# Two attentions and two feed-forward layers: subtraction and queries on ScalarE, values by blocks, new line tables and orders

## The chip, the cores and the metric

One Trainium2 chip, all 8 of its cores. Each core computes one of the 8 rows of the batch by itself; no core waits for another. The metric is the device time of the slowest core, in microseconds (us). Within a core five engines run programs of their own: PE (TensorE), DVE (VectorE), ACT (ScalarE), POOL (GpSimd) and SP (SyncE, which here only issues transfers). They meet at semaphores.

## What is computed

For each row, x is 512 tokens of 256 features and the context 64 tokens. Cut to what matters:

```
x = x + xattn0(layernorm(x), ctx)     # 16 heads of 16, softmax(q k^T + bias[bucket(mem - token)]) v, wo
x = x + experts(layernorm(x))         # gate = max softmax(x router), output of the one best of 8 experts
x = x + xattn1(layernorm(x), ctx)     # 16 heads, biases on q, k, v, o; scores / 4
x = x + ffn(layernorm(x))             # relu(x @ (tern*scale).T + gate * x v^T fb^T u^T)^2 @ (tern*scale).T
tern = clip(round(w / scale), -1, 1)  # scale: mean |w| of a row, for w_fc (1024x256) and w_proj (256x1024)
```

## The kernel before

The 512 tokens are worked in two chunks of 256 (chunk 0 holds the last 256 tokens), features on 2 x 128 partitions. Each engine runs a list of pieces written out by hand in `PROGRAMS`: `s0/1` is the piece "scores of attention 0" for chunk 1. No scheduler stands behind it: an engine runs its list in order and waits where a piece's inputs are not there. `HOMES` names the PSUM bank of each piece's result, and a piece also waits until the last user of its bank has freed it. `WARM` says how many matmuls on a tile of zeros (`idle`, 128x512, line 1103) PE does ahead of a piece.

Pieces, in the order of the work: `bl` and `bk` make lines of the relative bias by matmul (line 1143 for all 16 heads in three bf16 parts, line 1153 a second set with the first part alone, for key maxima); ACT copies them (lines 639 and 648) and stores them to DRAM, and SP reads them back as Toeplitz tables, `bm` (line 417, into `bmax`) and `bt` (line 424, into `bst`). `sa` is a small product of the side path, `ka` keys, `x0` to `x3` transposes of the normalised x, `q` queries (ACT rounds them to bf16 in `qb`, line 589 or 593; DVE keeps float32 in `q32`, lines 890 and 893), `m` scores in bf16 whose maximum over keys is taken by DVE (line 904), `t` their transpose, copied by ACT (line 600), `va` values, `s` scores, `w` and `v` sums and weighted sums, `d` and `r` inverses of the sums, `o` output with the residual. In `m0/1` each of four score tiles is a matmul by the keys and one that adds `bmax` through an identity. Then `g` is the router, `h` and `b` the chosen expert's bias, `ea0` to `eb3` the expert products (6 matmuls of 512 columns each, 16 such pieces), gated by ACT and DVE and added up by POOL (line 503) and DVE (line 982). `es` and `et` sum |expert weights| on ACT (line 657), from which the scale of all expert weights follows (`a0`, `g0`, `f0`). `st` sums |w| of the last layer's weights on ACT; `yf`, `yg`, `yw`, `yx` scale and round them there (line 709, by adding and later taking off 1.5*2^23), and `tf`, `tg`, `tw`, `tx` on DVE subtract and clip from above (line 1033), then clip from below in place (line 1034). SP turns the clipped weights by DMA transposes (line 431), and those of the side path (`tu`, line 436). `ub` is POOL's work for the side path, `l` the side product, `c0` to `c3` the hidden layer, `pa`, `pb`, `ya`, `yb` its output.

Of the kernel before, what the change touches and what calls it, by code (L numbers as in the profile page):

```python
# [1510 lines left out]
```

## Time and profile before

| | us |
|---|---|
| median of 3 runs | 123.34 (122.96 to 124.15) |
| the profiled execution | 123.45 |
| its span on the slowest core, 3 | 121.7 |
| spans of the 8 cores | 117.4 to 121.7 |
| PE busy | 104.9 (86% of the span), 751 matmuls |
| DVE, ACT, POOL busy | 83.7, 67.5, 46.0 |

All times in the profile are of the core named and count from its first instruction; the time outside the span is 123.45 - 121.7 = 1.75 us. A group of matmuls is listed with the time at which it starts and its length; matmuls overlap at their ends. The granted clock is 1.00 at 2.4 GHz and 0.50 at 1.2 GHz. "Idle before" in square brackets is how long the engine had nothing, and what ended it.

### The profile page before, as it was taken

The page shows a single profiled execution, that of the slowest core. Times are in us where ns is not written, and L with a number is a line of the kernel's source. Part 1 is how long each engine was busy: PE and PEld are TensorE (multiplying, and loading weights), DVE is VectorE, ACT ScalarE, POOL GpSimd, SP SyncE. Part 2 cuts the span into 40 slices and gives each one's busy share as a digit, 9 for nine tenths or more (in the row PEclk, how much of TensorE's full clock was granted, in tenths as well). Part 3 has the DMA queues.
Part 4 walks back from the last instruction along what each step waited for, and adds up shares of the span by engine and source line. Part 5 has one row for each costly group of instructions (what it writes and reads, how often), then busy time and mean ns, then how long its engine had stood idle before and what let it go on. Part 6 is the DMA issues. An engine that isn't in the chain of part 4 may idle for free.

```text
span 121.7 us, 2195 instructions; the slowest of 8 cores (117.4 to 121.7 us)
## 1 busy us (share of the span) xinstructions
PE 104.9 (86%) x751; PEld 64.1 (53%) x751; DVE 83.7 (69%) x226; ACT 67.5 (55%) x141; POOL 46.0 (38%) x70
## 2 busy tenths in 40 slices
PE   5949987889996979999999987876888896999980
PEld 2324774443674656443444344642464475888870
DVE  1065803748448697796997797999686878458972
ACT  4007058853485599989862212755661427899600
POOL 8304060691000208019579602008900103778340
PEclk9995589999999999999999999999999999999999
DMA  2999966689980000000000000000443080300004
GB/s 50 213 356 309 291 213 120 65 190 304 323 345 32 5 0 3 0 0 0 0 5 0 0 0 3 3 0 5 86 92 80 15 76 0 86 5 0 0 23 150
DMA packets 9238, 10.49 MB, mean 86 GB/s; under 512 B 5720, under 2 KB 7820, under 8 KB 8844
## 3 DMA queue, kind: packets, MB, share of 16 engines
q1 hardware_dynamic: 9012, 10.07, 31.1%
q10 hardware_dynamic: 216, 0.28, 0.9%
q8 instruction: 6, 0.10, 0.3%
q14 instruction: 4, 0.03, 0.1%
HBM read 8.50 MB, written 0.55 MB: 74 GB/s over the span
## 4 chain that ended last, share of the span: by engine, by line
PE 62%; DVE 14%; ACT 10%; issue 6%; DMA 5%; DVEq 0%
PE ps_r L1109 12%; PE ps_tp L1109 6%; PE ps_pj L1109 6%; DMA con_s<-con 5%; PE ps_nd L1109 3%; ACT tfn L700 3%; PE ps_r L1285 3%; PE ps_at L1109 2%; PE ps_r L1421 2%; PE ps_r L1420 2%; ACT prob L609 2%; PE ps_r L1250 2%; DVE att L923 2%; DVE tfn L1034 2%; DVE x L982 1%
## 5 line engine op out<-in xcount | busy, mean ns | idle before, releaser
L476 POOL TENSOR_TENSOR rstd<-ve,neghalf 128x2 f32<-128x2 f32 x8 | 5.6, 696 | 36.5 <-DVE ve L867 36.5
L554 POOL TENSOR_TENSOR ew_s<-prob 128x512 f32<-128x512 f32 x7 | 8.8, 1261 | 3.4 <-ACT prob L723 3.3
L1066 DVE TENSOR_TENSOR ewl<-ew_s,ewh 128x512 f16<-128x512 f32 x8 | 7.8, 999 | 1.9 <-POOL ew_s L554 1.9
L1103 PE MATMUL ps_r<-idle 128*128 128x512 bf16 x19 | 7.7, 562 | 1.3 <-DVE idle L746 1.3
L486 POOL TENSOR_TENSOR kb<-kraw,con_s 128x512 bf16<-128x512 f32 x4 | 4.1, 1042 | 8.0 <-DVE kd L778 8.0
L874 DVE TENSOR_SCALAR xn<-x,mv,rstd 128x256 f32<-128x256 f32 x16 | 5.7, 401 | 1.3 <-POOL rstd L476 1.3
L1250 PE MATMUL ps_at<-q,kd 32*128 32x256 f32 x16 | 4.9, 397 | 1.0 <-issue 0.9
L1250 PE MATMUL ps_r<-q,kd 32*128 32x256 f32 x28 | 5.0, 400 | 0.7 <-ACT mT L600 0.7
L664 ACT ACTIVATE ewh<-ew_s,sc 128x1024 f16<-128x1024 f32 x4 | 4.6, 1143 | 1.7 <-DVE sc L827 1.7
L848 DVE SCALAR_TENSOR_TENSOR ewl<-ew_s,sc,ewh 128x1024 f16<-128x1024 f32 x4 | 5.1, 1280 | 0.4 <-ACT ewh L664 0.4
L1109 PE MATMUL ps_r<-ewh,xh 128*128 128x512 f16 x14 | 5.3, 380 | 0.0
L1109 PE MATMUL ps_r<-ewl,xh 128*128 128x512 f16 x14 | 5.3, 379 | 0.0
L1109 PE MATMUL ps_r<-ewh,xl 128*128 128x512 f16 x14 | 5.3, 379 | 0.0
L904 DVE TENSOR_REDUCE mx<-ps_r 128x8 bf16<-128x512 f32 x8 | 5.2, 682 | 0.1
L503 POOL TENSOR_TENSOR x<-x,num 128x512 f32<-128x512 f32 x2 | 2.5, 1272 | 7.3 <-ACT att L683 7.3
L1103 PEld LDWEIGHTS ps_r<-idle 128*128 128x128 bf16 x19 | 2.3, 131 | 5.5 <-issue 4.0
L729 ACT ACTIVATE ewh<-prob 128x512 f16<-128x512 f32 x8 | 5.1, 632 | 0.3
L1421 PE MATMUL ps_r<-xl,tfc 128*128 128x256 f16 x20 | 4.9, 272 | 0.0
L1420 PE MATMUL ps_r<-xh,tfc 128*128 128x256 f16 x20 | 4.9, 272 | 0.0
L624 ACT ACTIVATE den<-ps_r 128x256 f32<-128x256 f32 x3 | 1.2, 385 | 6.5 <-PE ps_r L1285 6.5
L904 DVE TENSOR_REDUCE mx<-ps_at 128x8 bf16<-128x512 f32 x2 | 1.4, 685 | 4.9 <-PE ps_at L1109 4.9
L639 ACT ACTIVATE klines<-ps_r 4x448 bf16<-4x448 f32 x1 | 1.2, 1158 | 6.4 <-PE ps_r L1153 6.4
(383 smaller groups left out, 349.6 us busy)
## 6 DMA issues: line engine op xcount, KB each, us to landing
ew_s<-ew SPq DMA_DIRECT2D x1, 2048.0 KB, 12.4
wvo_s<-wvo SPq DMA_DIRECT2D x2, 512.0 KB, 14.1
wfc_s<-wfc SPq DMA_DIRECT2D x1, 1024.0 KB, 10.9
wp_s<-wp SPq DMA_DIRECT2D x1, 1024.0 KB, 14.3
bst<-token_lines SPq DMA_DIRECT2D x2, 320.0 KB, 6.8
x<-x SPq DMA_DIRECT2D x2, 256.0 KB, 6.2
wkq_s<-wkq SPq DMA_DIRECT2D x1, 512.0 KB, 8.8
out<-x SPq DMA_DIRECT2D x4, 128.0 KB, 1.7
```

What stands on the lines that cost most here:

```text
L476: pool.tensor_tensor(rstd[n][:, tiles(c)], ve[n][:, tiles(c)], neghalf[:, tiles(c)], ALU.pow).then_inc(ln_rstd[n], 1)
L554: pool.tensor_tensor(sq[:, ms, cols(c)], relu[:, ms, cols(c)], relu[:, ms, cols(c)], ALU.mult).then_inc(sq_ready[j][c], 1)
L729: act.activation(rh[:, ms, cols(c)], relu[:, ms, cols(c)], ACT.Square).then_inc(rh_ready[j][c], 1)
L848: dve.scalar_tensor_tensor(ewl[:, :, EP[ep]], ew_s[:, :, EP[ep]], sc[:, G_MOE, C_EW:C_EW + 1], ewh[:, :, EP[ep]], ALU.mult, ALU.subtract). ...
L874: dve.tensor_scalar(xn[n][:, i], xs[n][:, i], mv[n][:, i, 0:1], rstd[n][:, i:i + 1], ALU.subtract, ALU.mult).then_inc(xn_ready[n], 1)
L904: dve.tensor_reduce(mx[l][:, first_tile(c) + i].rearrange("p (j r) -> p j r", j=PJ)[:, :, 2 * m:2 * m + 2], at.psum[:].rearrange("p (j h s ...
L1066: dve.tensor_tensor(rl[:, ms, cols(c)], sq[:, ms, cols(c)], rh[:, ms, cols(c)], ALU.subtract).then_inc(rl_ready[j][c], 1)
L1103: pe.matmul(place(name, c).psum[:], idle[:, 0:P], idle[:, P:], start=True, stop=True)
L1109: last = pe.matmul(dst, lhsT, rhs, start=n == 0, stop=n == len(terms) - 1)
L1250: pe.matmul(dst[j], kd[l][ROW[j], m].rearrange("p c s -> p (c s)"), q32[l][ROW[j], m, cols(c)], start=True, stop=False)
L1420: pe.matmul(dst, tfc[:, m * KT + k], xh[3][:, k, cols(c)], start=k == 0, stop=False)
L1421: pe.matmul(dst, tfc[:, m * KT + k], xl[3][:, k, cols(c)], start=False, stop=False)
```

## The change

1. The subtraction of 1.5*2^23 goes from DVE to ACT, behind each rounding; DVE's two passes over a half of each weight become one, both clips at once.
2. `q32` of attention 1 is written by ACT (two more instructions a chunk) and no longer by DVE.
3. The values `vb` are zeroed once by POOL, and DVE writes only the two diagonal blocks, 64 partitions by 128 each.
4. Routing: the one-hot of both token tiles in one instruction, and the gate from it in one; `gi` and three instructions a chunk are gone.
5. `bk` and its four matmuls are gone: the key lines are a bf16 copy of the sums of `bl`, stored with two heads side by side where four stood. `bmax` is read by matmuls at a step of 2 elements, not 4, and its transfer has runs of 256 bytes, not 512. The token table comes in four transfers, not two.
6. The expert weights come in two transfers with a semaphore each; `es` waits for the first half only.
7. All orders, banks and fillers are new. `WARM` goes from `"bl/0": 14, "d1/0": 1, "ka0/0": 2, "m1/0": 1, "sa/0": 3, "x0/0": 2` to `"bl/0": 14, "ka0/0": 6, "o0/1": 2, "sa/0": 1, "t1/0": 1`.

```diff
+            def experts_in(c):
+                for k in range(KT):
+                    sp.dma_start(ew_s[:, k], ew[:, k]).then_inc(ld_moe[k], 16)
...
-                    src = bass.AP(kld.tensor, tile * P * 4, [[4, rows], [4 * NL, H // 4], [1, 4 * S]])
+                    src = bass.AP(kld.tensor, tile * P * KT, [[KT, rows], [KT * NL, H // 2], [1, KT * S]])
...
+                pool.memset(vb[l][:], 0.0)
...
+                        for m in range(KT):
+                            ins = act.activation(q32[l][:, m, cols(c)], src[:, m], ACT.Identity, bias=bq_s[:, m:m + 1])
+                        ins.then_inc(place(f"q{l}", c).freed, 1)
...
-            def key_line_copy(c):
...
+            def line_copies(c):
+                at = place("bl", c)
+                got = at.psum[0:H // 2, 0:KT * NL].rearrange("p (b n) -> p n b", b=KT)
+                act.wait_ge(at.ready, at.turn)
+                act.activation(klines[:], got, ACT.Copy).then_inc(klines_ready, 1)
+                act.wait_ge(klines_ready, 1)
                 act.dma_start(kld, klines[:]).then_inc(klines_stored, 16)
...
-                    act.wait_ge(ld_moe, 16)
+                    act.wait_ge(ld_moe[k], 16)
...
+                        ins = act.activation(w[:, m], w[:, m], ACT.Identity, bias=magic[:, 0:1], scale=inverse[:, m:m + 1])
+                    ins.then_inc(done, 1)
+                    act.wait_ge(done, n + 1)
+                    part = slice(n * parts, (n + 1) * parts)
+                    act.activation(tern[:, part], w[:, part], ACT.Copy, bias=-ROUND).then_inc(whole, 1)
...
-                    dve.tensor_tensor(vb[l][:], src.rearrange("p (a b) -> p a b", a=NP), bc(c_s["vmask"], 1, NP),
-                                      ALU.mult).then_inc(vb_ready[l], 1)
...
+                    for half in range(2):
+                        rows, own = slice(half * S, (half + 1) * S), slice(half * DH, (half + 1) * DH)
...
-                link(dve.tensor_scalar(gi[:, ts], gt[:, ts], inv[:, G_MOE, C_EW:C_EW + 1], None, ALU.mult))
-                for i in own:
-                    ins = dve.tensor_scalar(gse[:, i], eq[:, i], m2[:, i:i + 1], gi[:, i:i + 1], ALU.is_equal, ALU.mult)
-                link(ins)
+                dve.wait_ge(oh_ready, c + 1)
+                link(dve.scalar_tensor_tensor(gse[:, ts], oh3[:, ts, 0:E], inv[:, G_MOE, C_EW:C_EW + 1], bc(gt[:, ts], 2, E),
+                                              ALU.mult, ALU.mult))
...
-                    link(dve.tensor_scalar(tern[:, part], w[:, part], ROUND, 1.0, ALU.subtract, ALU.min))
-                    dve.tensor_scalar(tern[:, part], tern[:, part], -1.0, None, ALU.max).then_inc(done, len(ms))
+                    dve.wait_ge(whole, half + 1)
+                    dve.tensor_scalar(tern[:, part], tern[:, part], 1.0, -1.0, ALU.min, ALU.max).then_inc(done, len(ms))
...
-            def key_lines(c):
...
-                                terms.append((identb[:], bmax[:, i, m * 512:(m + 1) * 512].rearrange("p (a s i) -> p a i s", s=S, i=4)))
+                                terms.append((identb[:], bmax[:, i].rearrange("p (r s k) -> p k r s", s=S, k=KT)[:, m]))
```

What the new orders do at three places. PE, start of the program, before (`idle` is the filler, `vfb_s` the piece `sa`, `wk_s` the keys, `xn` the transposes, `xT,wq_s` queries, `kb` the scores for maxima, `wvo_s,ctx_s` values, `identb,mx` the piece `t0/0`):

```order
L1103 MATMUL ps_r<-idle 128x512 x14
L1143 MATMUL ps_r<-ohb,relp 8x224 x6
L1153 MATMUL ps_r<-ohb,relp 4x224 x2
L1153 MATMUL ps_tp<-ohb,relp 4x224 x2
L1103 MATMUL ps_r<-idle 128x512 x3
L1386 MATMUL ps_r<-vfb_s 128x16 x2
L1103 MATMUL ps_pj<-idle 128x512 x2
L1109 MATMUL ps_pj<-ctx_s,wk_s 128x64 x4
L1103 MATMUL ps_at<-idle 128x512 x2
L1180 MATMUL ps_at<-con_s,xn 128x128 x4
L1180 MATMUL ps_r<-con_s,xn 128x128 x4
L1109 MATMUL ps_r<-xT,wq_s 128x256 x4
```

and now:

```order
L1105 MATMUL ps_pj<-idle 128x512 x14
L1145 MATMUL ps_pj<-ohb,relp 8x224 x6
L1105 MATMUL ps_r<-idle 128x512
L1379 MATMUL ps_r<-vfb_s 128x16 x2
L1105 MATMUL ps_tp<-idle 128x512 x6
L1111 MATMUL ps_tp<-ctx_s,wk_s 128x64 x4
L1173 MATMUL ps_r<-con_s,xn 128x128 x8
L1111 MATMUL ps_r<-xT,wq_s 128x256 x4
L1111 MATMUL ps_r<-kb,qb 128x512 x4
L1111 MATMUL ps_pj<-xT,wq_s 128x256 x4
L1220 MATMUL ps_r<-identb,mx 128x128 x2
L1111 MATMUL ps_r<-wvo_s,ctx_s 64x256 x4
```

The two sets for `bk` are gone, six of the seven fillers behind `bl` now stand ahead of the keys, and `t0/0` has passed the values.

PE, attention 1, from the first queries on, before (`con_s,am` is `g1`, `diag,ones` is `f1`, `kb,qb` are the score tiles of `m1/0`, `q,kd` opens the scores `s1/0`):

```order
L1109 MATMUL ps_pj<-xT,wkq_s 128x256 x4
L1162 MATMUL ps_r<-con_s,am 4x128
L1103 MATMUL ps_r<-idle 128x512
L1109 MATMUL ps_r<-kb,qb 128x512 x2
L1109 MATMUL ps_tp<-kb,qb 128x512
L1109 MATMUL ps_at<-kb,qb 128x512
L1180 MATMUL ps_r<-con_s,xn 128x128 x4
L1168 MATMUL ps_r<-diag,ones 128x4
L1109 MATMUL ps_r<-xT,wkq_s 128x256 x4
L1227 MATMUL ps_at<-identb,mx 128x128 x2
L1250 MATMUL ps_r<-q,kd 128x256
```

and now:

```order
L1111 MATMUL ps_at<-xT,wkq_s 128x256 x4
L1111 MATMUL ps_tp<-kb,qb 128x512
L1111 MATMUL ps_nd<-kb,qb 128x512
L1111 MATMUL ps_r<-kb,qb 128x512
L1111 MATMUL ps_pj<-kb,qb 128x512
L1111 MATMUL ps_r<-wvo_s,ctx_s 64x256 x4
L1155 MATMUL ps_at<-con_s,am 4x128
L1105 MATMUL ps_r<-idle 128x512
L1220 MATMUL ps_r<-identb,mx 128x128 x2
L1173 MATMUL ps_nd<-con_s,xn 128x128 x4
L1243 MATMUL ps_tp<-q,kd 128x256
L1243 MATMUL ps_r<-q,kd 128x256 x2
```

The values, the transposes `x2/1` and the scores `s1/0` now come before the second queries. The key product `ka1` (`ctx_s,wkq_s`), which stood in attention 0, is now right ahead of `x2/0`, and one expert piece stands behind `x2/0`.

SP, the end of its list, before:

```order
L407 DMA wvo_s<-wvo 128x1024
L436 DMA_TRANSPOSE u<-ubig 128x8x128
L431 DMA_TRANSPOSE tfc<-tfn 128x8x128
L431 DMA_TRANSPOSE tpj<-tpn 128x8x128
L431 DMA_TRANSPOSE tfc<-tfn 128x8x128
L431 DMA_TRANSPOSE tpj<-tpn 128x8x128
L442 DMA out<-x 128x256 x4
```

and now:

```order
L408 DMA wp_s<-wp 128x2048
L437 DMA_TRANSPOSE tpj<-tpn 128x8x128
L437 DMA_TRANSPOSE tfc<-tfn 128x8x128 x2
L442 DMA_TRANSPOSE u<-ubig 128x8x128
L437 DMA_TRANSPOSE tpj<-tpn 128x8x128
L448 DMA out<-x 128x256 x4
```

The turning of the side path (`ubig`) has gone from the first of the five to the fourth; at the start of SP's list (not shown) the transfer of attention 1's key and query weights (512 KB) has moved ahead of `wvo_s` of attention 0, and `bvo_s` (256 KB) behind it.

## Rows read from the trace of the kernel before

**Rows 1.** Spans of all cores: span, mean granted clock.
```profile
core 3: 121.7 us, clock 0.972
...
core 5: 117.4 us, clock 0.996
```

**Rows 2.** Windows of core 3: busy time and count by engine, granted clock.
```profile
core 3: us, PE busy (x) PEld busy (x) DVE busy (x) ACT busy (x) POOL busy (x), PEclk, DMA share, GB/s
...
10.00:15.00 5.00, 5.00 (x19) 3.44 (x18) 2.97 (x15) 1.52 (x2) 1.04 (x2) 0.50 0.97 295
...
46.50:70.40 23.90, 23.67 (x133) 10.34 (x131) 19.47 (x61) 16.49 (x49) 14.31 (x13) 1.00 0.00 1
...
70.40:101.20 30.80, 24.73 (x208) 15.34 (x207) 25.72 (x70) 14.54 (x29) 7.53 (x21) 1.00 0.21 36
...
101.20:118.10 16.90, 16.75 (x150) 14.50 (x150) 12.17 (x18) 12.22 (x27) 10.46 (x10) 1.00 0.07 16
```

**Rows 3.** Chain of core 3, start: start, length, what.
```profile
12.91 1.60 PE ps_pj L1109 x8
...
15.36 0.87 PE ps_at L1180 x4
...
17.00 1.98 PE ps_r L1109 x8
...
24.73 0.45 PE ps_at L1250
```

**Rows 4.** Chain of core 0, 18 to 33: what its start waits for.
```profile
4.96 14.31 DMA wvo_s<-wvo
```

**Rows 5.** Windows of core 0, columns as in group 2.
```profile
20.00:25.00 5.00, 3.54 (x33) 1.81 (x29) 1.37 (x3) 2.53 (x5) 3.24 (x6) 0.62 0.63 101
```

**Rows 6.** Timeline of core 3 to 30: start, length, what, idle before.
```profile
19.49 1.90 ACT L657 ACTIVATE ewl<-ew_s 128x2048 f16<-128x2048 f32 x1
...
26.03 0.39 PE L1109 MATMUL ps_pj<-kb,qb 128*128 128x512 bf16 x1
...
26.26 0.61 PE L1109 MATMUL ps_pj<-bmax,identb 128*128 128x512 bf16 x1
...
26.98 0.69 DVE L904 TENSOR_REDUCE mx<-ps_pj 128x8 bf16<-128x512 f32 x1 [1.11 <-PE ps_pj L1109]
```

**Rows 7.** Chain of core 3, behind 46.
```profile
58.02 1.29 PE ps_r L1109 x6
...
80.44 0.45 PE ps_r L1250
...
90.52 1.10 PE ps_pj L1109 x4
...
101.25 0.28 PE ps_at L1424
```

**Rows 8.** Timeline of core 3, 66 to 104: ScalarE.
```profile
66.32 1.23 ACT L709 ACTIVATE wp_s<-wp_s,magic,spjr 128x1024 f32<-128x1024 f32 x1
...
74.45 0.84 ACT L593 ACTIVATE qb<-ps_pj,con_s 128x256 bf16<-128x256 f32 x2 [2.35 <-PE ps_pj L1109]
```

**Rows 9.** Timeline of core 3, 53 to 104: VectorE.
```profile
58.21 1.51 DVE L963 TENSOR_SCALAR gse<-eq,m,gi 128x8 f32<-128x8 f32 x2
...
79.08 0.87 DVE L893 TENSOR_SCALAR q<-ps_pj,con_s 128x256 f32<-128x256 f32 x2
...
86.34 0.64 DVE L1033 TENSOR_SCALAR tfn<-wfc_s 128x1024 f16<-128x1024 f32 x1
...
87.09 1.51 DVE L1034 TENSOR_SCALAR tfn<-tfn 128x1024 f16<-128x1024 f16 x1
```

**Rows 10.** Timeline of core 3, 53 to 60: GpSimd.
```profile
58.23 1.27 POOL L503 TENSOR_TENSOR x<-x,rdx 128x512 f32<-128x512 f32 x1
```

**Rows 11.** Timeline of core 3, 80 to 104: SyncE queue.
```profile
96.00 2.31 SPq L431 DMA_TRANSPOSE tfc<-tfn  x1
```

**Rows 12.** Source line 431: its transfers, issue to landing.
```profile
DMA to landing us min/median/max: 2.8/2.9/3.6
```

More of the change, by code:

```diff
@@ L150 @@
+        eb3/0 h/1 eb2/1 ea3/1 b/1 ea2/1 ka1/0 x2/0 eb3/1 q1/0 m1/0 va1/0 g1/0 t1/0 x2/1 s1/0 f1/0 q1/1 w1/0 m1/1 d1/0
+        sr/0 v1/0 t1/1 r1/0 s1/1 o1/0 w1/1 d1/1 v1/1 r1/1 x3/0 o1/1 l/0 c0/0 c1/0 x3/1 c2/0 l/1 c3/0 c0/1 c1/1 pa/0 c2/1
+        c3/1 ya/0 pb/0 yb/0 pb/1 pa/1 ya/1 yb/1
     """,
@@ L354, in xattn_ffn @@
         ld_x = [sem(f"ld_x{c}") for c in range(CH)]
-        ld_con, ld_rel, ld_ctx, ld_moe, ld_rt, ld_fc, ld_wp, ld_side = (
-            sem("ld_" + n) for n in "con rel ctx moe rt fc wp side".split())
+        ld_con, ld_rel, ld_ctx, ld_rt, ld_fc, ld_wp, ld_side = (
+            sem("ld_" + n) for n in "con rel ctx rt fc wp side".split())
+        ld_moe = [sem(f"ld_moe{k}") for k in range(KT)]
         ld_wq0, ld_wk0, ld_wkq1, ld_wvo = sem("ld_wq0"), sem("ld_wk0"), sem("ld_wkq1"), [sem(f"ld_wvo{l}") for l in range(2)]
@@ L701, in row_sums, with rounded @@
                     act.wait_ge(abs_sums, KT + m + 1)
-            def rounded(w, inverse, done, n, parts):
+            def rounded(w, tern, inverse, done, whole, n, parts):
                 def piece(c):
@@ L787, in piece @@
                     src = place(f"va{l}", c).psum[:, 0:D]
+                    dve.wait_ge(zeroed, 1)
                     if l == 1:
                         dve.wait_ge(ld_b, 16)
-                        link(dve.tensor_tensor(vbias[:], src, bvb, ALU.add))
-                        src = vbias[:]
-                    dve.tensor_tensor(vb[l][:], src.rearrange("p (a b) -> p a b", a=NP), bc(c_s["vmask"], 1, NP),
-                                      ALU.mult).then_inc(vb_ready[l], 1)
-                    if l == 0:
-                        dve.wait_ge(vb_ready[l], 1)
+                    for half in range(2):
+                        rows, own = slice(half * S, (half + 1) * S), slice(half * DH, (half + 1) * DH)
+                        dst, got = (t.rearrange("p (a b) -> p a b", a=NP)[:, :, own] for t in (flat(vb[l][rows]), src[rows]))
+                        if l == 0:
+                            ins = dve.tensor_copy(dst, got)
+                        else:
+                            ins = dve.tensor_tensor(dst, got, bvb[rows].rearrange("p (a b) -> p a b", a=NP)[:, :, own], ALU.add)
+                    ins.then_inc(vb_ready[l], 1)
+                    dve.wait_ge(vb_ready[l], 1)
                     dve.engine_nop().then_inc(place(f"va{l}", c).freed, 1)
@@ L888, in piece @@
                     src = place(f"q{l}", c).psum[:].rearrange("p (k t) -> p k t", k=KT)
-                    if l == 0:
-                        ins = dve.tensor_copy(q32[l][:, :, cols(c)], src)
-                    else:
-                        for m in range(KT):
-                            ins = dve.tensor_scalar(q32[l][:, m, cols(c)], src[:, m], bq_s[:, m:m + 1], None, ALU.add)
-                    ins.then_inc(place(f"q{l}", c).freed, 1)
+                    dve.tensor_copy(q32[l][:, :, cols(c)], src).then_inc(place(f"q{l}", c).freed, 1)
                 return piece
@@ L1025, in row_scales, with ternary @@
                 link(amax(G_FFN, C_SF, sfc[:]))
-            def ternary(w, tern, half, rounded, done):
+            def ternary(tern, half, whole, done):
                 def piece(c):
@@ L1083, in _ @@
                 **scales(G_FFN, lambda: None, ffn_after),
-                ka0=keys(0), ka1=keys(1), va0=values(0), va1=values(1), q0=queries(0), q1=queries(1), m0=maxima(0), m1=maxima(1),
+                ka0=keys(0), ka1=keys(1), va0=values(0), va1=values(1), q0=queries(0), m0=maxima(0), m1=maxima(1),
                 d0=inverses(0), d1=inverses(1), r0=attention(0), r1=attention(1), o0=residual(0), o1=residual(1),
@@ L1146, in bias_lines @@
                 last.then_inc(place("bl", c).ready, 1)
-            def key_lines(c):
-                pe.wait_ge(relp_ready, 1)
-                for i in range(2):
-                    free("bk", c, i)
-                    for b in range(2):
-                        last = pe.matmul(place("bk", c, i).psum[0:H // 4, b * NL:(b + 1) * NL],
-                                         relp[:, 0].rearrange("p (a i) -> p i a", i=4)[:, 2 * i + b], ohb[:], start=True, stop=True)
-                    last.then_inc(place("bk", c, i).ready, 1)
             def scales(g):
```

82 lines of the change are left out of this document (32 added, 50 removed), and 24 rows, old and new, of the table HOMES.

## The prediction

> **What bounds the kernel now.** I read the spans first. The cores do not wait for each other, so the time is that of core 3, whose span is 121.7 us against 117.4 for core 5, at granted clocks of 0.972 and 0.996 [rows 1]. The profiled execution took 123.45, so 1.75 us lie outside the span; it stands 0.1 above the median of 123.34. All sums below are made in core 3's time.
>
> Second, the windows of core 3. From 46.5 to 70.4 PE is busy for 23.67 of 23.90 us and from 101.2 to 118.1 for 16.75 of 16.90; only from 70.4 to 101.2 does it idle, for 30.80 - 24.73 = 6.1 us. In 10 to 15 its clock is granted at 0.50, so 1.2 GHz [rows 2]. So PE's own work bounds the experts and the last layer, attention 1 has holes, and what parts the cores is the start.
>
> Third, the chains of the start. On core 3 the fillers before `bl` had ended before the constants came, PE stood idle, and afterwards the keys took 1.60, at the low clock. The transposes begin at 15.36, the queries at 17.00, the scores `s0/0` at 24.73 [rows 3]. Between the last two lie the copy of the queries on ACT and then both sums of expert weights, the first from 19.49 for 1.90 [rows 6], with the copy of the maxima `mT` behind them. Core 0 has its full clock at that point but its values wait for `wvo_s` until 4.96 + 14.31 = 19.27 [rows 4], and after that hole its clock falls to 0.62 over 20 to 25 [rows 5]. So there are two ways to a late start: late constants, and a hole ahead of `s0/0`.
>
> **The change, part by part.**
>
> *Start.* Seven fillers stand behind `bl` before and after. The four instructions of `bk` go. An instruction of the size of these is a fraction of the 1.60 us that eight small ones of the keys take at the low clock; I take 0.4. `x0/0` then begins at about 14.9, and queries and everything up to ACT's sums moves by that 0.4. The sums themselves stay: 2 x 1.90 and their waits, which on core 3 are not waits for data, so the split transfer gives it nothing. `t0/0` no longer stands behind the values on PE, so `mT` follows at once on the sums, another 0.4; the values (about 1.1 long) then run beside the sums. Together -0.8. Bounds: 0, if the values now end last, and -1.6, if the clock comes back a piece earlier. On a core like 0, `wvo_s` lands behind 512 - 256 = 256 KB more; by the sizes on the page about 4,200 KB came in the 19.3 us up to it, so that is 1.2 later; the expert sums can start on half the weights, up to 1.5 earlier, and `t0/0` is out of the way. I take these two as cancelling, and the slowest core as still one like core 3.
>
> *Key maxima.* In `m0/1` a matmul by the keys takes 0.39 and the one that reads `bmax` at a step of four bf16 takes 0.61, so the step costs 0.22 each [rows 6]. There are four: 0.9 of PE. No row has a step of two; the bounds are 0.39 and 0.61. Its 4 bytes from element to element lie nearer to the 2 of the first than to the 8 of the second, and I take 0.39. Of the 0.9 PE gives back about 0.4, since `w0/0` right behind needs the last exponential of `s0/0`; and `t0/1` cannot come before DVE's four maxima (0.69 each [rows 6]), which only start 0.22 earlier. So `s0/1` comes 0.5 earlier. Bounds 0 and -0.9. The skill would have it otherwise. By the Trainium skill, SBUF — State Buffer, section "Door 1: The DMA port swizzle", a read is free as long as two accesses fall into a 16-byte line, up to 8 bf16. By that rule neither step costs anything and this part gives 0; the 0.61 against 0.39 speaks against it.
>
> *Attention 0 to the routing.* `ka1` (about 1.1) leaves a place where PE next waits for DVE's inverse and ACT's copy of it, so PE's hole there grows by as much: 0. In the routing, DVE's `gi` and two `gse` become one instruction. For chunk 1 the `gse` pair took 1.51 from 58.21 [rows 9], held up by POOL's addition from 58.23 for 1.27 [rows 10]. What hides it is PE's full row of expert products (1.29 each [rows 7]); in that stretch DVE's gain is worth 0.
>
> *Experts and attention 1.* `ka1` now costs its 1.1 inside the full stretch, and one expert piece (1.29) moves behind `x2/0`, where it covers the copy of the transposes as the values did. The stretch that ended at 70.4 ends at 70.4 + 1.1 - 1.3 - 0.2 (its hole) = 70.0; `x2/0` (0.65 for four transposes) and the expert piece bring the queries `q1/0` to 72.0, with the values still to do. They take 1.98 as in [rows 3], so end at 74.0. `m1/0` must then wait for their rounding on ACT, 0.84 [rows 8], with nothing of PE to cover it: with a tenth on each side it starts at 74.95. DVE begins its maxima 0.4 later and ends them at 75.4 + 4 x 0.68 = 78.1; half a normalisation (0.4) and `x2/1` (0.65) follow, and `s1/0` begins at 79.2, before 80.44 [rows 7]. Now `q1/1` and `f1` are still open: `s1/0` (1.35), `f1` (0.3) and `q1/1` (2.0) end at 82.8, and cover the exponentials. Rounding brings `m1/1` to 83.9, and ACT's second pass over `q1` (0.84 again) holds a bank of it until 84.4. DVE's maxima end at 87.0, and only then comes its inverse for `d1/0` (0.4); ACT's copy (0.6) and `r1/0` (0.65) bring `s1/1` to 88.9, and that piece's 1.35 brings `o1/0` to 90.2, before 90.52 [rows 7]. That is -0.3.
>
> *Ternary.* DVE loses four passes, of 0.64 for weights in [rows 9]. ACT gains four subtractions of 1024 elements, each about 1.0 to 1.2 by its rounding of the same size, 1.23 [rows 8], and four instructions of `q32`, 1.7. These 6 us lie where ACT waited for PE, except `yx/0`: it now ends near 77.8, and `mT` of `t1/0` is wanted at 78.4. Without that margin of 0.6 each us late is a us on `s1/0`. The Trainium skill, ScalarE: Activation LUTs, section "Rules for kernel authors", says adds belong on VectorE, up to three times faster. By length it is right (0.64 against above 1.0); what counts is who waits. If ACT were the one waited for, the four passes would cost 4 x 0.5 = 2 us more than they free.
>
> *Last stretch.* From `o1/0` at 90.52 to the first hidden piece's last operand at 101.25 [rows 7] DVE sets the pace. Its first pass for `tg` (0.64 as in [rows 9], of which by my estimate 0.15 was in the way, since ACT and PE work on `r1/1` beside it) goes, and `l/0` (0.42) no longer stands behind the statistics of chunk 1: -0.55. `x3/1` moves one piece later, so `l/1` waits for its low half: +0.35. The other pieces of the last layer fill PE as before, and its end follows its start.
>
> Sum: -0.8 - 0.5 - 0.3 - 0.55 + 0.35 = -1.8, so 123.45 - 1.8 = 121.65; against the median 0.1 less. I say **121.6**.
>
> **The rivals.**
>
> *ACT becomes the bound.* For it: 6 us more on ACT, `yx/0` 0.6 ahead of `mT`. Against it: 67.5 busy of 121.7. If `q1/0` ends late, two queued pieces of about 2.2 each slip in front; price +1.2, so 122.8.
>
> *The side path's table is last.* `tu` now stands behind `tw`, `tf` and `tg` on SP. A DMA transpose holds SP for up to 2.31 [rows 11] and lands 2.8 to 3.6 after its issue begins [rows 12]. With `tg` ready at 93.7 and one such 2.31, `tu` is issued at 96.0 and lands at 99.0 to 99.6; `c0/0` wants it at 99.4. The margin is about zero, and the price up to +1.2: 122.8.
>
> *The start gives nothing.* The slowest core is one like 0, which pays for `wvo_s`; then -0.8 becomes +0.4 and the step of two costs as four did: 123.3. The change would then have no effect that shows.
>
> *Slower: the low clock lasts through the queries.* No fillers stand between the keys and the transposes now, and `wvo_s` is later, so a hole of 1 us more may open before `s0/0`. If the clock stays at 0.50 through both pieces of queries, each 1.98 [rows 3] doubles: +4, and with the -1.0 that is left of the rest and the 0.8 lost, 123.45 + 4 - 1.0 = 126. It decides against the change from about 2.5 us at the low clock beyond what core 3 has now. For it: core 0's 0.62. Against it: behind `bl` PE has as many fillers as before, and `t0/0` and the values now fill one hole each where both stood behind one.
>
> **How the numbers follow.** Forecast 0.52, ACT 0.10, side table 0.08, no effect 0.18, slower 0.12. The forecast's own range is 120.0 (start -1.6, maxima -0.9, 0.4 more in attention 1) to 122.6. A measurement of this kernel can tell about 1%, so 122.1 and 124.6 are the bounds. The forecast lies below 122.1 in some nine of ten: faster 0.48. Within 1% come the rest of it, the two rivals at 122.8, no effect, and some of the last: 0.40. Slower 0.12. To leave out no more than 2 in 10, the range goes from 119.9 to 123.9.
>
> **What would show it.** `s0/0` on the slowest core near 23.9 at the same arrival of the constants; matmuls that read `bmax` at about 0.39; `s0/1` 7.0 or less behind `s0/0`; `m1/0` about 1 us after the end of the queries, `s1/0` to `o1/0` about 11; `u3` landing just before `c0/0`. A wait of PE for `u3` or for `mT` behind line 716 would make it wrong, and so would a granted clock of 0.50 beyond 17 us on the slowest core.

## The result, and the profile after

The changed kernel took 118.53 us (median of 4, 118.04 to 120.37) beside 123.15 for the kernel before; the ratio is 0.965 (0.960 to 0.970). A second comparison gave 119.19 beside 122.77, ratio 0.972 (0.965 to 0.979). Over all ten executions the median is 118.97, 3.8 below 122.77. The forecast of 121.6 had the sign and about half of the size, and 118.53 lies below its range of 119.9 to 123.9. The ratios and their intervals compare fast executions alone, those in which neither half of the chip was behind the other and the time lay within 1.5% of the quickest.

Busy times and the granted clock, from the page of the changed kernel; the profiled execution took 118.04, its longest span is 116.2:

```profile
PE 99.1 (85%) x748; PEld 61.5 (53%) x748; DVE 78.2 (67%) x213; ACT 71.9 (62%) x148; POOL 46.3 (40%) x72
...
PEclk9999999999999999999999999999999999999999
```

VectorE has 5.5 us less than before (83.7), ScalarE 4.4 more (67.5), TensorE 5.8 less. Of those 5.8, some 2.4 are the clock: the page before is of core 3, which ran in part at 0.50 ([rows 2]), and core 2 of the same execution, at full clock, had TensorE busy for 102.5. No core of the changed execution lost its clock. These are windows of core 3 to set beside [rows 2], cut within 0.4 us of the same pieces:

```profile
core 3: us, PE busy (x) PEld busy (x) DVE busy (x) ACT busy (x) POOL busy (x), PEclk, DMA share, GB/s
10.00:15.00 5.00, 3.92 (x26) 3.12 (x24) 1.93 (x8) 1.79 (x4) 2.04 (x2) 1.00 1.00 307
41.97:64.80 22.83, 22.83 (x136) 10.81 (x134) 17.18 (x54) 20.23 (x55) 11.55 (x10) 1.00 0.00 1
64.80:94.80 30.00, 25.14 (x215) 15.63 (x215) 22.67 (x66) 15.27 (x30) 10.01 (x23) 1.00 0.26 37
94.80:111.90 17.10, 16.69 (x150) 14.48 (x150) 11.82 (x20) 11.95 (x26) 11.02 (x10) 1.00 0.08 16
```

The full stretch has no hole left and is shorter, attention 1 is 0.8 shorter, the last layer 0.2 longer. The chain of core 3, start (to set beside [rows 3]) and behind 60 ([rows 7]):

```profile
8.22 5.77 DMA key_lines<-klines
...
14.44 7.37 DMA bmax<-key_lines
...
22.06 0.61 PE ps_r L1111 x2
...
22.76 2.49 DVE mx L909 x4
...
66.70 1.74 PE ps_at L1111 x8
...
69.55 0.39 PE ps_tp L1111
...
73.71 0.45 PE ps_tp L1243
...
78.77 2.48 DVE mx L909 x4
...
84.26 1.06 PE ps_tp L1111 x4
...
94.77 0.28 PE ps_tp L1417
```

`m0/1` at 22.06 waits for a transfer that nobody waited for before. The timeline of core 3 has the pieces of the start that the prediction spoke of ([rows 6]), and the margin of `mT` in attention 1:

```profile
14.79 1.90 ACT L660 ACTIVATE ewl<-ew_s 128x2048 f16<-128x2048 f32 x1
...
20.28 0.48 PE L1243 MATMUL ps_tp<-q,kd 32*128 32x256 f32 x1
...
22.06 0.38 PE L1111 MATMUL ps_r<-kb,qb 128*128 128x512 bf16 x1 [0.41 <-DMA bmax<-key_lines]
...
22.27 0.39 PE L1111 MATMUL ps_r<-bmax,identb 128*128 128x512 bf16 x1
...
71.19 1.06 ACT L716 ACTIVATE tpn<-wp_s 128x1024 f16<-128x1024 f32 x1
72.97 0.38 ACT L610 ACTIVATE mT<-ps_r 128x256 bf16<-128x256 bf16 x1 [0.73 <-PE ps_r L1220]
```

**Where the 3.8 us lie.** Behind the first matmul by `bst` in `s0/1` the cores agree among themselves, so core 3 can be compared with core 3 from there:

| from that matmul to | before | changed | difference |
|---|---|---|---|
| `q1/0` | 39.94 | 38.59 | -1.36 |
| `t1/0` | 46.96 | 44.71 | -2.24 |
| `s1/0` | 47.96 | 45.76 | -2.20 |
| `o1/0` | 58.04 | 56.24 | -1.79 |
| first product with `u` | 68.77 | 66.83 | -1.94 |
| last matmul (its start) | 85.48 | 83.85 | -1.64 |

The last digits are rounded one by one. Each execution lists span and mean granted clock of its eight cores, and a core that lost its clock for a while is later for that alone, so cores with a mean of 0.99 or more are called undisturbed here and looked at by themselves. Their median span is 118.5 in the kernel before (88 of the 128 cores of 16 executions beside the second comparison) and 115.6 in the changed one (56 of 80): -2.9, of which 1.64 lie behind `s0/1` and about 1.3 ahead of it. The slowest of eight was at 120.95 before, 2.45 above its undisturbed cores, and is at 117.15 now, 1.55 above. That is the third part, -0.9. Ten executions may flatter it: in 36 executions of eight variants below that differ from the changed kernel in the start or in one expert piece alone, the slowest core stands 2.2 above the undisturbed cores of its variant, so, as an estimate, a quarter to a half of the 0.9 would last.

### The profile page after: what moved, and what is told of

The parts are those of the page before. It is cut to its first block, busy times and chain, and to the rows that moved or that the text cites. A ratio compares the mean times of both kernels' runs of the same rounds, so it can differ in the third digit from the quotient of the medians.

```text
span 116.2 us, 2191 instructions; the slowest of 8 cores (115.1 to 116.2 us)
## 1 busy us (share of the span) xinstructions
PE 99.1 (85%) x748; PEld 61.5 (53%) x748; DVE 78.2 (67%) x213; ACT 71.9 (62%) x148; POOL 46.3 (40%) x72
## 4 chain that ended last, share of the span: by engine, by line
PE 60%; DMA 16%; DVE 13%; ACT 5%; issue 4%; ACTq 0%; SPq 0%; DVEq 0%
PE ps_r L1111 17%; DVE mx L909 6%; DMA key_lines<-klines 6%; DMA bmax<-key_lines 5%; DMA rel_s<-rel 5%; PE ps_at L1111 5%; PE ps_tp L1111 3%; PE ps_pj L1111 3%; PE ps_nd L1111 3%; PE ps_r L1278 2%; PE ps_r L1243 2%; PE ps_r L1247 2%; PE ps_r L1435 2%; PE ps_r L1434 1%; ACT prob L619 1%
## 5 line engine op out<-in xcount | busy, mean ns | idle before, releaser
L1111 PE MATMUL ps_r<-ewh,xh 128*128 128x512 f16 x20 | 7.6, 381 | 0.0
L1111 PE MATMUL ps_r<-ewl,xh 128*128 128x512 f16 x20 | 7.6, 379 | 0.0
L619 ACT ACTIVATE prob<-ps_r 128x512 f32<-128x512 f32 x9 | 5.1, 601 | 2.4 <-PE ps_r L1249 2.4
L1111 PE MATMUL ps_r<-wvo_s,att 128*128 128x256 f32 x16 | 4.5, 401 | 1.9 <-DVE att L928 1.5
L1105 PE MATMUL ps_pj<-idle 128*128 128x512 bf16 x14 | 4.6, 503 | 1.3 <-DVE idle L752 1.3
L641 ACT ACTIVATE rdx<-rd 128x512 f32<-128x512 f32 x4 | 2.5, 630 | 3.9 <-DVE rd L920 3.8
L985 DVE SCALAR_TENSOR_TENSOR x<-ps_r,gse,x 128x256 f32<-128x256 f32 x10 | 4.5, 478 | 0.1
L1111 PE MATMUL ps_r<-kb,qb 128*128 128x512 bf16 x8 | 2.8, 382 | 2.0 <-ACT qb L596 0.9
L1111 PEld LDWEIGHTS ps_r<-wvo_s,att 128*128 128x128 f32 x16 | 2.7, 189 | 3.4 <-ACT prob L619 1.2
L712 ACT ACTIVATE wfc_s<-wfc_s,magic,sfcr 128x256 f32<-128x256 f32 x8 | 4.1, 590 | 0.0
```

Source lines behind the costliest of these rows:

```text
L619: act.activation(prob[l][:].rearrange("p (m j) t -> p j m t", m=KT)[:, j, :, cols(c)], at.psum[:].rearrange("p (m t) -> p m t", m=KT), ACT ...
L985: return dve.scalar_tensor_tensor(xs[2][:, i], place(expert_piece(ep, ii), c).psum[:, h * D:(h + 1) * D], gse[:, i, e:e + 1], xs[2][:, i], ...
L1105: pe.matmul(place(name, c).psum[:], idle[:, 0:P], idle[:, P:], start=True, stop=True)
L1111: last = pe.matmul(dst, lhsT, rhs, start=n == 0, stop=n == len(terms) - 1)
```

## The experiments

**Pieces and orders apart.** The changed kernel with orders, banks and fillers of the kernel before, whose programs then differ from before only in this (and in VectorE's, which loses `q1/0` and `q1/1`):

```diff
-        bk/0 x0/0 x0/1 bl/0 k0/0 q0/0 ...
+        bl/0 x0/0 x0/1 k0/0 q0/0 ...
-        bl/0 bk/0 sa/0 ka0/0 ...
+        bl/0 sa/0 ka0/0 ...
```

> The changed kernel's pieces (ternary and queries on ScalarE, values by blocks, short routing, wide key lines, two transfers of expert weights) with the orders, banks and fillers of the kernel before; only `bk` is left out of the orders and `q1/0`, `q1/1` out of VectorE's. If the orders bring most of the 4.6 us between 123.15 and 118.53: 121.5 to 122.7 (0.987 to 0.996 of before), and from the first matmul by `bst` in `s0/1` to the last matmul about 85.3 us, as 85.5 before and 83.8 after. If the pieces themselves bring it: 119 to 120 (0.967 to 0.975), and about 84 us for that stretch.

121.84 us beside 122.52, ratio 0.992 (0.986 to 0.998); undisturbed cores 117.7, and on core 3 85.46 from `s0/1` to the end, beside 85.48 in the kernel before. So the pieces give 0.7 to 0.8, all of it in the start, and behind it nothing that is left at the end: `s1/0` comes 0.39 later there, `o1/0` 0.28 and the first product with `u` 0.42 earlier, and the last layer gives that back. What is gained behind `s0/1` needs the new orders. Do the new orders need the pieces? Two parts were taken back, first together, then each alone:

```diff
-                    act.activation(tern[:, part], w[:, part], ACT.Copy, bias=-ROUND).then_inc(whole, 1)
...
-                    dve.tensor_scalar(tern[:, part], tern[:, part], 1.0, -1.0, ALU.min, ALU.max).then_inc(done, len(ms))
+                    link(dve.tensor_scalar(tern[:, part], w[:, part], ROUND, 1.0, ALU.subtract, ALU.min))
+                    dve.tensor_scalar(tern[:, part], tern[:, part], -1.0, None, ALU.max).then_inc(done, len(ms))
```

```diff
-        ... va1/0 g1/0 f1/0 m1/1 ...
+        ... va1/0 q1/0 g1/0 f1/0 q1/1 m1/1 ...
```

> The changed kernel with the ternary subtraction (four first passes) and the second queries of layer 1 (four instructions) back on VectorE, in the new orders. By the prediction these moves gave next to nothing before the last layer and 0.15 in it: 118.5 to 118.8, and the same holes of TensorE. Rival: the new orders live on the time that VectorE is spared, so maxima, inverse or layer norm come late: 119.2 to 120.

127.38 us, ratio 1.044 (1.037 to 1.051): slower than the kernel before. TensorE and VectorE of core 1, from the timeline:

```profile
73.11 0.69 DVE L1035 TENSOR_SCALAR tfn<-wfc_s 128x1024 f16<-128x1024 f32 x1
...
75.28 0.88 DVE L897 TENSOR_SCALAR q<-ps_at,con_s 128x256 f32<-128x256 f32 x2
...
76.22 0.27 PE L1155 MATMUL ps_at<-con_s,am 128*4 128x128 f32 x1 [4.59 <-DVE q L897]
```

`g1` takes the bank of `q1/0`, which is free only when VectorE has copied it, behind `tf` and `va1`. `g1` stands ahead of `t1/0` and `s1/0`, so 4.6 us stop TensorE, and the clock of all eight cores falls at that hole (on core 1 it is 0.66 over 75 to 80). The subtraction alone:

> The changed kernel with only the ternary subtraction back on VectorE (two passes for each half instead of one). Theory: no hole of TensorE ends with it, apart from `tf` ahead of `g1` and `tg` in the last layer: 118.6 to 119.2. Rival: it holds back layer norm and maxima of attention 1 and gives a good part of the 9 us of the kernel with both parts back: 121 or more.

122.23 us, ratio 0.989 (0.984 to 0.994). It is the rival. Core 2: three waits of TensorE that the changed kernel does not have on that core, the pass of VectorE that makes one of them, and what GpSimd did at that time:

```profile
76.59 0.35 PE L1159 MATMUL ps_r<-diag,ones 4*128 4x4 f32 x2 [0.90 <-DVE diag L819]
...
83.74 2.50 POOL L500 TENSOR_TENSOR x<-x,bvo_s 128x512 f32<-128x512 f32 x2
...
85.22 1.56 DVE L1033 TENSOR_SCALAR tpn<-wp_s 128x1024 f16<-128x1024 f32 x1
...
87.80 1.13 PE L1109 MATMUL ps_r<-wvo_s,att 128*128 128x256 f32 x4 [0.93 <-DVEq L1048]
...
97.08 0.27 PE L1411 MATMUL ps_tp<-xh,tfc 128*128 128x256 f16 x1 [0.58 <-DMA u<-ubig]
```

Each first pass stands in the new orders directly ahead of something that TensorE wants: `tf` ahead of the scales of `f1` (0.90), `tw` ahead of the row scales, whose bank `o1/0` needs (0.93), `tf` and `tg` with their transfers ahead of the table `u`. The waits do not add up: `s1/0` is not later, `o1/0` 0.93 and the first product with `u` 2.1 later than in the changed kernel, and from `s0/1` to the end it is 86.67, so +2.8.

Not all of this is the place in the order. The pass at 85.22 takes 1.56, and the same pass 0.68 in the kernel before. It began while GpSimd's addition was running, and ended 0.55 after it. In the profiles of the kernel before, of the changed kernel and of this run all 37 passes over 1 us of these two instructions (all cores together) began beside an operation of GpSimd on two tensors (an addition or, in the last layer, a multiplication) and ended 0.28 (f16 read) or 0.55 (f32 read) after it. So up to 0.9 of the wait ahead of `o1/0` is a meeting with GpSimd, and the pass at another place might cost less; no run shows that.

The queries alone, and placed early:

```diff
-        ... m1/0 n2b/1 tf/0 va1/0 g1/0 f1/0 m1/1 ...
+        ... m1/0 q1/0 n2b/1 tf/0 va1/0 g1/0 f1/0 q1/1 m1/1 ...
```

> The changed kernel with only the second queries of layer 1 back on VectorE, the first chunk's directly behind the maxima of `m1/0`, the second's ahead of `m1/1`. Theory: with both parts back TensorE waited 4.6 us ahead of `g1`, whose bank `at` the queries hold until VectorE has copied them behind `tf` and `va1`; earlier in VectorE's order they free it at about 73.3 instead of 69.8, `g1` stands ahead of `t1/0`, so `s1/0` comes about 1.5 late: 120 to 121. Rival: it is VectorE's added time that costs, wherever it stands: 123 or more.

120.71 us, as the theory had it; the hole ahead of `g1` is 1.76, the stretch 84.92: +1.1, and 86.53 on the two of eight cores whose clock fell behind that hole. In the old orders these moves, together with the other pieces, are worth nothing behind the start; in the new ones taking them back costs 2.8 and 1.1, and together 6.6 to 7.4 (90.5 to 91.2), with the queries behind `tf` and the lost clock in it.

**Two order changes of attention 1, back alone.**

```diff
-        ... ea2/1 ka1/0 x2/0 eb3/1 q1/0 m1/0 ...
+        ... ea2/1 eb3/1 ka1/0 x2/0 q1/0 m1/0 ...
```

> The changed kernel with the last expert piece `eb3/1` (1.29 us) back ahead of `ka1/0` and `x2/0`, so that nothing stands between the transposes `x2/0` and the queries `q1/0`. Theory: `q1/0` begins 0.9 later (the copy of the transposes, 0.6 and its waits, is then uncovered): spans 0.9 longer, 119.4. Rival: the attention behind it waits for VectorE and not for `q1/0`, and the time stays at 118.5.

119.32 us, ratio 0.977 (0.969 to 0.985); stretch 84.92, +1.1, and `q1/0` 0.94 later: the expert piece behind `x2/0` is worth its cover, as the theory had it. The time itself is only 0.1 to 0.4 above the changed kernel's; the undisturbed cores, 116.8 against 115.6, show it.

```diff
-        ... va1/0 g1/0 t1/0 x2/1 s1/0 f1/0 q1/1 w1/0 ...
+        ... va1/0 g1/0 x2/1 f1/0 q1/1 t1/0 s1/0 w1/0 ...
```

> The changed kernel with `x2/1`, `f1` and the queries `q1/1` ahead of `t1/0` and `s1/0` on TensorE and ScalarE, as before. Theory: `s1/0` begins about 2 us later, and the exponentials behind it have only `m1/1` to cover them; `o1/0` comes 1.5 later: 120.0. Rival: `m1/1` and VectorE's four maxima come as much earlier as `s1/0` comes later, since they set `s1/1` and `o1/0`: 118.5, and the 1.8 us that the new kernel gains behind `s0/1` come from elsewhere.

126.56 us: both were wrong by far. Core 5, the only one of that execution with its full clock:

```profile
72.64 0.67 PE L1173 MATMUL ps_nd<-con_s,xn 128*128 128x128 f32 x4 [1.19 <-DVE xn L884]
...
74.47 0.35 PE L1161 MATMUL ps_r<-diag,ones 4*128 4x4 f32 x2 [1.16 <-DVE diag L822]
...
81.42 1.07 PE L1278 MATMUL ps_r<-prob,con_s 128*32 128x256 f32 x16 [2.20 <-ACT prob L619]
```

ScalarE's order went back as well, but VectorE's was left as it is in the changed kernel, where layer norm and scales come behind the maxima; an order that goes back on some engines alone waits for the others. `s1/0` came 4.5 later, not 2, and behind such holes six of the other seven cores lost their clock. The test says that the orders belong together, not what this one is worth.

**The start.** One transfer again for the expert weights, both sums behind it:

```diff
-                for k in range(KT):
-                    sp.dma_start(ew_s[:, k], ew[:, k]).then_inc(ld_moe[k], 16)
+                sp.dma_start(ew_s[:], ew).then_inc(ld_moe[0], 16)
```

> The changed kernel with the expert weights in one transfer and both sums waiting for it. Theory: the first sum then starts near 17.3 as on core 0 before, instead of 15.3, the copy `mT` ends 2 us later, and `s0/0` begins 1.3 us later on most cores (the values, behind `wvo_s` until 19.3 to 20.3, hide the rest): 119.7 to 120.0 against 118.5. Rival, as in the prediction: the values and `wvo_s` set the start, and the split gives nothing: 118.3 to 118.8.

119.16 us, ratio 0.969 (0.962 to 0.976). The first sum begins at 16.5 in the middle core instead of 15.0, but `s0/1` only 0.3 to 0.45 later, since the values wait for `wvo_s` and `m0/1` for `bmax` meanwhile; undisturbed cores 116.0. The time lies between theory and rival, nearer to the rival. The other way round, the split alone in the kernel before:

> The kernel before with the expert weights in two transfers, nothing else. Theory: on cores at full clock the first sum then starts near 15, not near 17 behind its data, `s0/0` begins about 0.7 earlier (as 21.2 with the changed kernel's pieces in these orders, against 21.9), and the hole ahead of `s0/0` shrinks, so that the low clock that three of eight cores of the kernel before had from 21 us on is gone: slowest span 1 us shorter, 121.7. Rival, as the prediction had it: nothing for a core that was not waiting for them, 122.6.

123.00 us beside 122.89, though the ratio is 0.989 (0.983 to 0.994); undisturbed cores 118.2 against 118.4, `s0/0` at 21.3 in the middle core against 21.9. So 0.2 to 0.6, not 1. Then `t0/0`, behind the values again in the changed kernel, and ahead of them in the kernel before:

```diff
-        ... q0/1 t0/0 va0/0 s0/0 ...
+        ... q0/1 va0/0 t0/0 s0/0 ...
```

> The changed kernel with the transposes `t0/0` behind the values `va0` on TensorE, as before. Theory: the values wait for `wvo_s` until 19.3 to 20.3, so `t0/0` moves from 18.6 to about 20.6 in the middle core, the copy `mT` ends near 21.4 instead of 19.5, and `s0/0` comes 0.8 later: spans 0.8 longer, 119.3. Rival, with the 0.4 that the prediction gave this: 118.9; by the one that DVE's copy of the values sets `s0/0`, nothing.

> The kernel before with only `t0/0` ahead of `va0` on TensorE. By the prediction 0.4 of the start: 122.2. In the changed kernel the reverse cost 0.9 at `s0/0`, but there the sums end at 18.9; here the sums of expert weights end near 21 on ScalarE, and the copy `mT` stands behind them, so that TensorE's order should give nothing: 122.6.

Behind the values: 120.34, ratio 0.984 (0.973 to 0.996), undisturbed cores +0.8, as the theory said. Ahead of them in the kernel before: 122.29, ratio 0.997 (0.992 to 1.001), `s0/0` at 22.1: nothing. There the sums end ScalarE's queue at 21.3 whatever TensorE does. Again a pair: the order pays only where the split has let ScalarE go.

The fillers, with the places of before in the changed kernel and the other way round:

```diff
-WARM = {"bl/0": 14, "ka0/0": 6, "o0/1": 2, "sa/0": 1, "t1/0": 1}
+WARM = {"bl/0": 14, "ka0/0": 2, "o0/1": 2, "sa/0": 3, "t1/0": 1, "x0/0": 2}
```

> The changed kernel with the fillers of its start placed as before (3 at `sa`, 2 at `ka0`, 2 at `x0` instead of 1 and 6), the others as in the changed kernel. If the place of the fillers is what keeps the clock up through keys and transposes, low clocks come back on some cores (mean clock of a core 0.97 to 0.985, its span 119 to 121): 120.5 to 122. If their place is nothing: 118.5 within 0.5, since their number is the same.

> The kernel before with the start's seven fillers placed as in the changed kernel (1 at `sa`, 6 at `ka0`, none at `x0`). In the profiles so far a fall of the clock in the start lasted 6.8 us in four of five cores with the old places (five more of 6.8 against fourteen of 3.4 with the new ones). Theory: the new places halve it in most cores, whose loss goes from 2.5 to 1.3 us, and the slowest core of eight gains 0.7: 121.9. Rival: chance, 122.7, as all cores between them fall as often.

119.91 us (three of 32 cores fell), between its two expectations, and 123.47 beside 123.01. Undisturbed cores have 115.7 and 118.7, as with the other places. The place of the fillers gives nothing that shows on them. All three that fell in the first were at a mean of 0.97, so at the low clock for long, where in the changed kernel 5 of 24 were; too few to tell whether the place shortens a fall, and with the new places in the kernel before 6 of 16 were still long.

The key lines: `lk1` behind `bt` on SyncE, and wider reads of `bmax` from DRAM:

```diff
-        ... le/0 lk1/0 lv0/0 bm/0 lr/0 lb/0 bt/0 lf/0 lv1/0 ...
+        ... le/0 lv0/0 bm/0 lr/0 lb/0 bt/0 lk1/0 lf/0 lv1/0 ...
```

> The changed kernel with SyncE's load `lk1` (512 KB, the keys and queries of layer 1) moved from ahead of `lv0` to behind `bt`. Theory: `bmax` lands 5.6 to 7.4 us after its issue in the changed kernel, against 3.6 before, because `lk1` is in the queues ahead of it; moved, `bmax` lands in about 4, the holes of 0.4 to 1.0 us ahead of `m0/1` on cores 2, 4 and 5 close, and `wvo_s` comes 1.2 earlier: 117.5 to 118.1. Rival: the packets of `bmax` (256 bytes instead of 512) make it late, whatever is ahead; and the copy `mT` sets `s0/0`, not `wvo_s`: 118.3 to 118.7 and the same landing of 5.6 to 7.4.

```diff
-                    src = bass.AP(kld.tensor, tile * P * KT, [[KT, rows], [KT * NL, H // 2], [1, KT * S]])
+                    src = bass.AP(kld.tensor, tile * P * 4, [[4, rows], [4 * NL, H // 4], [1, 4 * S]])
```

> The changed kernel with `bmax` read from DRAM four heads at a time (512 bytes in a piece) instead of two (256 bytes). The lines are still stored two heads wide, so its values are other than the reference's: only the time counts. Theory: the landing falls from 5.0 to 7.4 us to about 4, the holes of 0.4 to 1.0 ahead of `m0/1` on three cores close, and undisturbed cores come to 115.3: 118.6 beside 119.2 for the changed kernel. Rival: what is ahead of it in the queues makes it late, and the landing stays.

`lk1` late: 118.99, ratio 0.968 (0.963 to 0.974), undisturbed cores at 114.8, so -0.8. Wide reads: 120.08, undisturbed cores at 115.7, no gain. The landing of `bmax` on core 3 with wide reads, which is about as late as in the changed kernel (6.6 to 7.4), and then with `lk1` late, issued at about the same time:

```profile
DMA to landing us min/median/max: 6.4/6.7/7.0
```

```profile
DMA to landing us min/median/max: 3.4/4.2/5.0
```

What is ahead in the queues makes `bmax` late, not the size of its pieces. Before, it landed in 3.0 on core 3, but was issued only at 17.2.

**The version that the runs point to:** `bt` directly behind `bm` as well, since with `lk1` late `bst` landed last on some cores. Beside it stands `lk1` late with four fillers moved ahead of `bl`:

```diff
-        ... le/0 lk1/0 lv0/0 bm/0 lr/0 lb/0 bt/0 lf/0 lv1/0 ...
+        ... le/0 lv0/0 bm/0 bt/0 lr/0 lb/0 lk1/0 lf/0 lv1/0 ...
```

> The changed kernel with SyncE's order `lv0 bm bt lr lb lk1` instead of `lk1 lv0 bm lr lb bt`. With `lk1` late the undisturbed cores came to 114.8, but some of them to 116.7: there `bst` landed last, at 26.9, and `s0/1` waited 1.1 for it. Theory: with `bt` ahead of two small loads it lands 1.7 earlier, and all undisturbed cores are near 114.7: 118.3, below both kernels. Rival: what is left is the price of the low clock in the slowest core, and the time stays at 118.9.

> The changed kernel with `lk1` moved behind `bt` as in e4_lk1_late, and with four of the six fillers of `ka0` moved ahead of `bl`, where TensorE waits up to 2.2 us for the constants (18 and 2 instead of 14 and 6). Theory: the hole ahead of `bl` brings the low clock; with it filled no core falls, and every span is that of the undisturbed cores of e4_lk1_late, 114.8: the slowest near 115.7, the time near 117.5. Rival: `bl` comes up to 0.9 later, and with it `key_lines`, `bmax` and the keys, so that all cores are later by 0.5 and the low clock falls later in the start: 118.5 or more.

The first: 118.58 us, ratio 0.963 (0.959 to 0.967), undisturbed cores 114.8, none above 115.7. Its undisturbed cores are 0.8 below the changed kernel's, but its median only 0.4 below 118.97: the slowest of eight, often one that had lost its clock, stands 2.0 above them in these six executions. The second: 119.02, undisturbed cores 114.9, and 11 of 48 cores still fell. But its edit did not close the hole ahead of `bl`. In its profile three of eight cores still had one of 0.8 to 1.1 us, and the two that fell (at 11.2 and 11.6) are two of these three; core 6:

```profile
7.96 0.73 PE L1145 MATMUL ps_pj<-ohb,relp 32*8 32x224 bf16 x6 [1.13 <-DVE relp L769]
```

So this run does not test the hole. All the profiles together say more. Of their 160 cores 31 fell in the start, and TensorE had stood idle for 0.50 to 2.45 us on every one of them, on 30 ahead of `bl` and on one ahead of `sa`; of the 55 without an idle stretch of 0.5 by then none fell. But 74 others had one and did not fall, the longest 2.16. Such a hole stood ahead of every fall, and does not by itself bring one.

**The clock.** The changed kernel again, and the kernel before again for a second profile:

> The changed kernel itself, timed again beside the three that follow, as their base and for the number of cores that run at the low clock: 7 of 32 had a mean clock below 0.99 in its first four executions, 23 of 104 in thirteen of the kernel before. Theory: as many cores fall in both, but the fall costs a core of the changed kernel 1.2 us (span 117.1 against 115.9) and one of the kernel before 1.5 to 2.6 (119.9 to 121.0 against 118.4); so the median stays within 118.3 to 119.3, and cores near 0.970 are seldom. Rival: the low clock is as long as before, and the first four executions were lucky: 119.5 or more.

> The kernel before, once more, for a second profile. Its first one showed three of eight cores at the low clock from 21 us on, ahead of `s0/0`, beside holes of 1.45 and 1.46 us; none of 120 other core profiles did. Theory: the second sum of expert weights ends near 21 and the hole ahead of `s0/0` brings it, so it comes again in one core or more, where `s0/0` to `s0/1` then takes over 9 us instead of 7.7. Rival: it was chance and does not come again.

The first as the theory had it, 119.19; cores with a mean below 0.99 are as many as before (24 of 80 and 40 of 128), those below 0.976 fewer (5 and 15), though so few tell little. The second profile showed the late fall again, on core 1. Windows and chain:

```profile
19.00:22.00 3.00, 1.31 (x10) 0.70 (x10) 1.27 (x3) 2.94 (x6) 1.04 (x2) 0.99 0.44 84
22.00:26.00 4.00, 3.85 (x28) 2.02 (x29) 1.30 (x4) 1.53 (x4) 3.56 (x6) 0.58 0.90 183
```

```profile
5.02 14.28 DMA wvo_s<-wvo
...
20.74 1.40 issue
22.15 0.76 PE ps_at L1250
```

TensorE is idle for 1.4 us while ScalarE is full with the sums (2.94 of 3.00), the clock falls as in [rows 5], and `s0/0` to `s0/1` takes 9.1 instead of 7.7. Five of 24 cores show this in the three profiles of the kernel before (one of them with moved fillers), none of 16 in those with the split or with `t0/0` ahead alone, and none of 120 in those of the changed kernel and its variants, the one in the old orders among them. The hole alone does not do it: the other 19 of those 24 cores have one of 0.9 to 1.5 at the same place and keep their clock there.

## Why the prediction was right and wrong

Of the forecast's -1.8, -1.3 lay ahead of the tables in `s0/1` and -0.5 behind; measured are -1.3, -1.64 and, in no term, -0.9 in the slowest core. The steps that failed are the sizes behind `s0/1`, attention 1 above all, and the slowest core.

**The start and the key maxima** (-0.8 and -0.5): on undisturbed cores right in the sum, 1.3. `s0/0` comes 1.0 to 1.3 earlier in the middle core (21.9 to 20.6 and 20.9). It was wrong about how: the split gives a part on most cores, and without it `t0/0` ahead gives nothing, so "another 0.4" was no term of its own. The matmuls that read `bmax` take 0.39 at the step of two, as taken (the step of four was not put back alone). The term itself is borne out by the pieces in the old orders, where `s0/1` is 7.31 behind `s0/0` on all eight cores and was 7.75: -0.4. By the rule in the Trainium skill, SBUF — State Buffer, section "Door 1: The DMA port swizzle", neither step costs; the step of four did (0.61, [rows 6]), the step of two doesn't. `s0/1` is 7.4 behind `s0/0` in the middle core, not 7.0: 7.2 where nothing is in the way, and 7.7 to 8.2 on the four cores where `bmax` lands last, a wait that the prediction did not name. Priced on core 3, from [rows 6], it had looked only at what TensorE does with the lines, not at when they land.

**The slowest core.** The prediction moved core 3 along with the others. The slowest of eight came 0.9 nearer to the undisturbed cores, and no term stood for that. The 0.62 of [rows 5] was in its hands as the sign of a second kind of fall, used only for the slower rival; it was a loss of the kernel before that could go. It did go, in every profile of the new pieces. That it makes up the 0.9 is not shown, and the share of cores with a mean below 0.99 has not changed (30 and 31%); part of the 0.9 is the luck of ten executions, as said above. What, besides a hole, brings the falls of the first 18 us stays open.

**Attention 0 to the routing** (0): right, `o0/0` stands 5.18 behind `s0/1` in both kernels, and `ka1` out of it gave nothing there.

**Experts and attention 1** (-0.3): the step that failed most. `o1/0` came 1.79 earlier. By parts: `q1/0` 1.36 earlier where 0.4 was said (72.0 against 72.42 before). Of the 0.96 between them, `ka1` costs 0.84 in the full stretch and not 1.1, `x2/0` with the expert piece takes 1.73 and not 2.0, and the rest, about 0.4, lies in the stretch, where every hole closed and 0.2 had been taken off; from `m1/0` to `s1/0` 4.16 where the working had 4.25, right; from `s1/0` to `o1/0` 10.48 where it had 11.0. So the mechanism of the reordered piece was right, its cover worth 1.1 alone (e6), and two sizes were wrong: the way to `q1/0` by 0.96 and that from `s1/0` to `o1/0` by 0.5. What shortened the second is not taken apart by any run.

**Ternary and queries to ScalarE** (0): the size 0 fits the old orders, where all pieces together end at 0, and is wrong as a term of this change. The prediction gave VectorE's freed passes a value only in the last stretch (0.15) and let them count as idle time in attention 1, since VectorE had idle time there before. With the new orders it has none in the places that matter: e12 and e13 show 2.8 (with the meetings with GpSimd in it) and 1.1. The margin of `yx` to `mT` was forecast as 0.6 and is 72.97 - 72.25 = 0.72. By length VectorE is the faster engine for such adds, as the Trainium skill, ScalarE: Activation LUTs, section "Rules for kernel authors", has it (0.69 against 1.06 here), but 1.06 where nobody waits is cheaper than 0.69 ahead of `f1`.

**Last stretch** (-0.55 and +0.35): the first came as -0.15 (`o1/0` to the first product with `u`, 10.73 before, 10.58 now). From `o1/1` on it is -0.34, near the 0.4 given to `l/0`; from `o1/0` to `o1/1` it is +0.19, where VectorE's freed pass was to give 0.15. The second came as +0.31, the right size. Its reason, the later place of `x3/1`, is not shown: TensorE waits 0.41 ahead of `l/1` now, but also 0.34 with the pieces in the old orders, where `x3/1` has its old place and the last layer is 0.40 longer.

**Rivals.** ScalarE did not become the bound. The side table did come last, on core 6, and by 0.13 on core 1:

```profile
95.05 0.27 PE L1413 MATMUL ps_tp<-xh,tfc 128*128 128x256 f16 x1 [0.56 <-DMA u<-ubig]
```

The wait of 0.56 stands in place of one of 0.49 that the other cores have behind it, so the first product with `u` came only 0.1 later than theirs (66.93 behind `s0/1`): a price of 0.1 and not 1.2. No core stayed at the low clock through both pieces of queries, as the slower rival wanted.

## What to carry to other kernels

Where a change moves work between engines and rewrites the orders as well, price the pair, not the parts: here the pieces alone gave nothing behind the start, and the new orders with one or two of the moves undone ended 1.7 to 8.4 us above the changed kernel, up to 4% above the old one. Ask for each instruction taken off an engine what the new order puts directly behind its place, and what another engine does beside it. And where the time is that of the slowest of eight cores, read the others too: what only some of them show (a fall of the clock, a late landing) is a term of its own.
